# Weights' places freed batch by batch during the text queries, the first expert block ahead of the text's projection, the early routing spread

### Which function is being tuned?

```python
def reference(...):
    h = tok_ref(x, W, gamma)                            # patches @ W, layernorm without bias: (8, 256, 256)
    h = concatenate([h, txt_ref(x_txt, weight)], 1)     # ternary table 32000 x 256, scale from mean |weight|: (8, 288, 256)
    h = h + attn_ref(layernorm(h), W_DKV, W_UK, W_UV, W_UQ, W_O)
    h = h + ffn_ref(layernorm(h), ...)
    return h

def attn_ref(x, ...):
    c_kv = x @ W_DKV                                    # 64 latents
    k, v, q = c_kv @ W_UK, c_kv @ W_UV, x @ W_UQ        # heads of 16
    return (softmax(causal(q k^T / 4)) v) @ W_O

def ffn_ref(tgt, Wr, br, W1, b1, W2, b2, gamma, beta):  # E = 8, FF = 1024, D = 256
    logits = tgt @ Wr^T + br
    top_v, top_i = top_k(logits, 2)
    router_w = the softmax of top_v at top_i, 0 elsewhere
    o = relu(tgt @ W1[e]^T + b1[e]) @ W2[e]^T + b2[e]   # for every expert e
    return layernorm(tgt + sum_e router_w[e] * o, gamma, beta)
```

### What was edited?

- Keys and values of a batch now lie side by side (`k_b`, `v_b`), so that w2 of experts 2, 3 and 4 is loaded as soon as the text queries of the batches on that place are done (`KV_DONE`). The turned text probabilities `pt_txt` move from `region` to `scratch` (where `kx` was), `ptx` to the place of the query weights, `v_txt` and the text mask to `work` and `n1`. All of w1 is loaded by the end of attention; w2 of experts 5 and 1 stay behind the text, and b1 follows the early index.
- TensorE turns the rows of block 0 ahead of the last `text_weigh_text` and does its up product before the text's projection; block 1's turn and up product stand before the transposes of the text rows' norm. The 24 products with the identity (`idle_products(10)` and `(14)`) go.
- VectorE copies the w1 of blocks 0 and 1 before it adds up the last text context; the norm of the text rows follows in `text_end`.
- The early routing is cut up: `early_first` and `early_second` come one step sooner, the part of `early_ranks` that finds blocks of experts goes into the last attention batch, `early_weights` too, and slots, blocks and index stand elsewhere in the text. The late routing goes in other pieces between blocks 0 to 5.

```diff
-        W1_EARLY = (*range(O_PT // (DC * FF)), E - 1)
-        W1_MID = range(O_PT // (DC * FF), O_PTT // (DC * FF))
-        W1_LATE = range(O_PTT // (DC * FF), E - 1)
+        W1_EARLY = (*range(O_PT // (DC * FF)), E - 2, E - 1)
+        W1_MID = range(O_PT // (DC * FF), E - 2)
...
+        pt_txt = scratch[:, 8 * NI:16 * NI].rearrange("p (s h c) -> p s h c", s=2, h=2)
...
+        KV = 2 * T + 2 * D
+        kv = region[:, o:o + B * KV]
+        KV_DONE = [min(-(-(i + 1) * FC * D // KV), B) for i in range(4)]
...
         def tail_sp(sp):
-            sp.wait_ge(s_tS, 2 * B)
-            load_w2(sp, W2_ROWS, W2_KEYS)
             sp.wait_ge(s_tpv, B)
             sp.wait_ge(s_tpx, B)
-            load_w1(sp, W1_LATE)
-            sp.dma_start(b1_sb, b1).then_inc(s_lw1, 16)
-            load_w2(sp, W2_KEYS, E - 1)
+            load_w2(sp, 5, 6)
             sp.wait_ge(s_lge, B)
             sp.wait_ge(s_n2st, 16 * B)
             sp.wait_ge(s_acc, 16 * B)
-            load_w2(sp, 0, W2_ROWS)
+            load_w2(sp, 1, 2)
...
@@ SyncE, behind the table
             load_w1(sp, W1_EARLY)
-            load_w2(sp, E - 1, E)
+            load_w2(sp, E - 2, E)
             store_n2(B - 2)
             sp.wait_ge(s_pv, 6 * B)
             load_w1(sp, W1_MID)
+            load_w2(sp, 0, 1)
             sp.wait_ge(s_tw, 1)
             sp.dma_start(wt_early.rearrange("p (k t) -> p k t", k=TOP), top_w[:, :, 0:ET]).then_inc(s_wst, 16)
+            for i in range(2):
+                sp.wait_ge(s_tpv, KV_DONE[i])
+                load_w2(sp, 2 + i, 3 + i)
             store_n2(B - 1)
+            sp.wait_ge(s_tpv, KV_DONE[2])
+            load_w2(sp, 4, 5)
+
+            sp.wait_ge(s_idx, 3)
+            sp.dma_start(b1_sb, b1).then_inc(s_lw1, 16)
             tail_sp(sp)
...
@@ VectorE, the tail
             dve.wait_ge(s_lw1, 16 * (E + 1))
+            dve.wait_ge(s_tpv, B)
             weights_of(0, 0, True)
             weights_of(1, 1, True)
+            text_end()
+            weights_of(2, 0, False)
             dve.wait_ge(s_lg, B + 1)
...
             late_pick()
-            weights_of(2, 0, False)
-            late_ranks()
-            late_weights()
             dve.wait_ge(s_b2, 16)
             rows_out(0, 0, True)
             weights_of(3, 1, False)
-            late_hot(0)
+            late_weights()
+            late_ranks()
             rows_out(1, 1, True)
             weights_of(4, 0, False)
-            late_hot(1)
+            late_places()
             rows_out(2, 0, False)
             weights_of(5, 1, False)
+            late_hot(0)
+            late_hot(1)
+            rows_out(3, 1, False)
+            weights_of(6, 0, False)
             late_hot(2)
             late_hot(3)
-            rows_out(3, 1, False)
-            weights_of(6, 0, False)
+            rows_out(4, 0, False)
+            weights_of(7, 1, False)
             late_experts()
             late_index()
-            rows_out(4, 0, False)
-            for n in range(5, EB):
+            rows_out(5, 1, False)
+            for n in range(6, EB):
...
+            def text_end():
+                text_context(B // TG - 1)
+                after_attention(B)
+                router_logits(B - 1)
+                after_norm(B, n1)
...
@@ TensorE, the end of the text and the tail
+                if b == B + 1:
+                    pe.wait_ge(s_ttx, B)
+                    first_rows(pe)
                 if b >= 3:
                     text_weigh_text(b - 2)
+            first_up(pe)
             pe.wait_ge(s_tcx, B // TG)
...
-            pe.wait_ge(s_blk, 1)
-            rows_t(0, 0)
-            idle_products(10)
+            rows_t(1, 1)
+            up(1, 1, True)
             pe.wait_ge(s_n2, B + 1)
             transposes(n1, b_misc).then_inc(s_n2t, 1)
-            idle_products(14)
-            up(0, 0, True)
+            rows_t(2, 0)
             pe.wait_ge(s_n2te, B + 1)
...
-            rows_t(1, 1)
-            up(1, 1, True)
-            rows_t(2, 0)
-            late_prefix()
             pe.wait_ge(s_lw2, 16 * E)
             down(0, 0, True)
...
@@ VectorE, the attention batches
+                if b + 2 == B:
+                    early_first()
                 maxima(b, 0)
...
                 scan(b, ON_DVE[0])
+                if b + 1 == B:
+                    early_weights()
                 maxima(b, 1)
...
                 elif b + 2 == B:
-                    early_first()
+                    early_second()
                 else:
-                    early_second()
+                    early_blocks_of_experts()
...
             early_ranks()
+            early_experts()
             context(B - 1, 0, 0)
...
-                    if b <= 4:
-                        early_slots(b - 1)
-                    if b == 2:
-                        early_weights()
-                    if b == 3:
-                        early_experts()
-                    if b == 4:
-                        early_blocks()
...
+                if b in (1, 2, 4):
+                    early_slots((b + 2) // 2)
+                if b == 4:
+                    early_blocks()
+                if b == 6:
+                    early_index()
```

More of the change, by code:

```diff
@@ L95, in early_fusion_kernel @@
         oo = o
[L98 to L103, removed]
-        oz = region[:, oo:oo + 64].rearrange("p (a c) -> p a c", a=2)
[L105 to L115, removed]
+        vz = region[:, o:o + FC * D].rearrange("p (s a k d) -> p s a k d", s=2, a=2, k=2)
+        assert FC * D == 8 * D
+        o += FC * D
+        n2 = region[:, o:o + IT * D].rearrange("p (t d) -> p t d", t=IT)
+        n2_t = region[:, o + IT * D:o + IT * D + DC * NI].rearrange("p (k n) -> p k n", k=DC)
+        oo = o + IT * D + DC * NI
+        oz = region[:, oo:oo + 64].rearrange("p (a c) -> p a c", a=2)
+        v_last = region[:, oo + 64:oo + 64 + 2 * D].rearrange("p (k d) -> p k d", k=2)
+        assert oo + 64 + 2 * D <= o + FC * D
+        o += FC * D
+        KV = 2 * T + 2 * D
+        kv = region[:, o:o + B * KV]
+        assert (B - 1) * KV + 2 * T <= 4 * FC * D
+        k_b = [kv[:, b * KV:b * KV + 2 * T].rearrange("p (f t) -> p f t", f=2) for b in range(B)]
+        k_text = kv.rearrange("p (b x) -> p b x", b=B)[:, :, 0:2 * T].rearrange("p b (f t) -> p f b t", f=2)[:, :, :, NI:T]
+        v_b = [kv[:, b * KV + 2 * T:(b + 1) * KV].rearrange("p (k d) -> p k d", k=2) for b in range(B - 1)] + [v_last]
+        KV_DONE = [min(-(-(i + 1) * FC * D // KV), B) for i in range(4)]
+        o += 4 * FC * D
         hr = region[:, o:o + IT * D].rearrange("p (t d) -> p t d", t=IT)
-        o += IT * D
-        assert o <= E * DC * FF + (E - 1) * FC * D
         h_all = sb("h_all", [P, TILES, D])
@@ L208, in early_fusion_kernel @@
         n1 = carve(P, IT, D)
+        ptx = wq_sb.rearrange("p k d -> p (k d)")
+        v_txt = work[:, O_XT + 7 * NI:O_XT + 7 * NI + B * 64].rearrange("p (b f z) -> p b f z", b=B, f=2)
+        mask_t = n1[:, 0, 0:2 * NT].bitcast(BF16)
         mx = ctx_txt.rearrange("p f b n -> p f (b n)")
@@ L456, in tail_pool @@
                     pool.wait_ge(s_n2st, 16 * (B + 1))
-                if n + 3 < NBLK:
+                if n and n + 3 < NBLK:
                     gather(n + 3)
@@ L806, in idle_products, with block_rows, block_up, first_rows @@
                 nc.tensor.matmul(bk[:, 0:P], ident[:], ident[:], start=True, stop=True)
+        def block_rows(pe, n, par):
+            pe.wait_ge(s_xg[par], n // 2 * 16 + 16 if isinstance(n, int) else (n - par) * 8 + 16)
+            if not (isinstance(n, int) and n == 0):
+                pe.wait_ge(s_xgte, n)
+            for k in range(DC):
+                last = nc.tensor.transpose(xt_ps[:, k * P:k * P + P], xg[:, par, k * P:k * P + P], ident[:])
+            last.then_inc(s_xgt, 1)
+        def block_up(pe, n, par, first):
+            pe.wait_ge(s_xgte, n + 1)
+            pe.wait_ge(s_wcur, n + 1)
+            if not first:
+                pe.wait_ge(s_ht, n - 1)
+            for c in range(FC):
+                for k in range(DC):
+                    last = nc.tensor.matmul(hid[par][c // 4][:, c % 4 * P:c % 4 * P + P],
+                                            w1_cur[:, par, k, c * P:c * P + P], xg_t[:, k, :],
+                                            start=(k == 0), stop=(k == DC - 1))
+            last.then_inc(s_w1, 1)
+        def first_rows(pe):
+            pe.wait_ge(s_blk, 1)
+            block_rows(pe, 0, 0)
+        def first_up(pe):
+            block_up(pe, 0, 0, True)
         def tail_pe(pe, transposes):
+            def rows_t(n, par):
+                block_rows(pe, n, par)
+            def up(n, par, first):
+                block_up(pe, n, par, first)
             def late_prefix():
@@ L819, in late_rows @@
                 last.then_inc(s_ip, 1)
[L821 to L840, removed]
             def down(n, par, first):
@@ L884, in tail_pe @@
                 down(n, n % 2, n == 1)
+                if n == 3:
```

(135 more changed lines are left out.)

95 lines of the change are left out of this document (49 added, 46 removed).

### Where does the old version spend its time?

One profiled execution on the slowest core, in us unless ns is written; L12 is line 12 of the kernel. 1 busy time (PEld: TensorE's weight loads), 2 busy tenths in 40 slices (PEclk: granted clock), 3 DMA queues, 4 the chain that ended last, 5 costly groups with the idle time before them and its releaser, 6 DMA issues.

```text
span 685.8 us, 18039 instructions
## 1 busy us (share of the span) xinstructions
PE 615.0 (90%) x6992; PEld 507.2 (74%) x6993; DVE 367.6 (54%) x781; ACT 280.2 (41%) x710; POOL 267.2 (39%) x326
## 2 busy tenths in 40 slices
PE   8889999999998898989789899999999999999600
PEld 6556677676776675558789799999999999999600
DVE  5466787887878888534767323223223232232155
ACT  2656748668445253432223232332423323324123
POOL 6100203101030014442164677645545555455347
PEclk9999999999999998559999999999999999999955
DMA  7765674856310713049421212221222222222143
GB/s 244 259 221 190 215 232 167 284 173 247 108 49 2 278 58 162 33 153 409 134 39 24 39 33 38 38 38 31 38 39 32 41 34 38 38 31 38 20 151 128
DMA packets 38028, 77.64 MB, mean 113 GB/s; under 512 B 6512, under 2 KB 26160, under 8 KB 35792
## 3 DMA queue, kind: packets, MB, share of 16 engines
q1 hardware_dynamic: 28240, 65.23, 27.3%
q0 software_dynamic: 9728, 11.56, 10.3%
HBM read 62.98 MB, written 13.79 MB: 112 GB/s over the span
## 4 chain that ended last, share of the span: by engine, by line
PE 66%; DVE 9%; ACT 7%; issue 5%; DMA 4%; POOL 3%; DVEq 2%; POOLq 2%; SPq 1%; ACTq 0%
PE bank L851 19%; PE quad L837 19%; ACT region L1142 3%; DVE work L1311 2%; PE bank L1801 2%; PE bank L1679 2%; DMA region<-table 2%; PE bank L1779 2%; PE quad L1752 2%; PE quad L1719 2%; ACT region L1110 2%; PE bank L1933 2%; PE quad L1689 1%; PE bank L1792 1%; PE quad L1918 1%
## 5 line engine op out<-in xcount | busy, mean ns | idle before, releaser
L837 PEld LDWEIGHTS quad<-work,scratch 128*128 128x128 f32 x1376 | 160.2, 192 | 4.1 <-issue 1.3
L851 PE MATMUL bank<-region,work 128*128 x688 | 159.2, 386 | 3.2 <-ACT work L504 2.3
L837 PE MATMUL quad<-work,scratch 128*128 128x128 f32 x1376 | 160.7, 275 | 1.4 <-issue 0.9
L851 PEld LDWEIGHTS bank<-region,work 128*128 128x128 f32 x688 | 129.7, 193 | 20.7 <-issue 4.1
L443 POOL DMA_INDIRECT sum_rows<-work x43 | 82.7, 1923 | 119.3 <-DVE work L731 115.9
L728 DVE TENSOR_TENSOR work<-bank,work 128x256 f32<-128x256 f32 x43 | 18.3, 425 | 165.4 <-PE bank L851 163.5
L496 ACT ACTIVATE work<-bank 128x256 f32<-128x256 f32 x43 | 16.5, 383 | 217.4 <-PE bank L826 217.4
L504 ACT ACTIVATE work<-quad,scratch 128x128 f32<-128x128 f32 x344 | 93.1, 391 | 4.6 <-PE quad L837 4.6
L1311 DVE TENSOR_REDUCE work<-quad 128x4 f32<-128x1024 f32 (+1 forms) x48 | 56.5, 1220 | 19.3 <-PE quad L1715 14.7
L1142 ACT ACTIVATE region<-quad 128x1024 f32<-128x1024 f32 x48 | 46.7, 1029 | 31.9 <-PE quad L1752 30.1
L1110 ACT ACTIVATE region<-region 128x1000 f32<-128x1000 f32 x52 | 53.7, 1039 | 14.2 <-DMA region<-table 14.0
(11 more groups left out here) (279 smaller groups left out, 881.5 us busy)
## 6 DMA issues: line engine op xcount, KB each, us to landing
region<-table SPq DMA_DIRECT2D x64, 500.0 KB, 4.5
region<-w SPq DMA_DIRECT2D x16, 1024.0 KB, 12.4
region<-sum_rows SPq DMA_DIRECT2D x9, 256.0 KB, 4.8
work<-x_patches SPq DMA_DIRECT2D x8, 256.0 KB, 5.4
n_rows<-region SPq DMA_DIRECT2D x8, 256.0 KB, 3.2
sum_rows<-region SPq DMA_DIRECT2D x8, 256.0 KB, 3.6
out<-region SPq DMA_DIRECT2D x8, 256.0 KB, 2.2
early_rows<-region SPq DMA_DIRECT2D x4, 256.0 KB, 6.3
```

The source lines that it names most:

```text
L837: last = nc.tensor.matmul(hid[par][c // 4][:, c % 4 * P:c % 4 * P + P], w1_cur[:, par, k, c * P:c * P + P], xg_t[:, k, :], start=(k == 0), ...
L851: last = nc.tensor.matmul(y_ps[par][:, 0:D], h_t[:, par, c, :], w2_sb[:, e, c, :], start=(c == 0), stop=(c == FC - 1))
```

### What were the times without the change?

| | before |
|---|---|
| time, median of 3 runs | 685.3 us (682.9 to 687.7) |
| profiled execution, its own time | 688.09 us |
| its span | 685.8 us |
| TensorE matmuls busy | 615.0 us (90%) |
| VectorE busy | 367.6 us (54%) |
| ScalarE busy | 280.2 us (41%) |
| GpSimd busy | 267.2 us (39%) |
| share of the chain that ended last | TensorE 66%, VectorE 9%, ScalarE 7% |

### What was expected?

The prediction took the hand-over from text queries to expert blocks to bound the kernel, with TensorE the limit after it. Hand-over -8, blocks -2.5 and attention +1.5 gave -9, so 676 us, range 668 to 684.

### Faster or slower?

Run time went down by 1.4%.

The median went from 685.51 to 676.66 us (20 runs each; 682.32 to 690.72 before, 672.28 to 684.01 after), a ratio of 0.9859 with a 95% interval of 0.9836 to 0.9881. The ratios in this document are taken over fast executions alone (of the 20 after, one, at 684.01 us, was in the slower state), so they are not quite the quotients of the medians. The profiled execution after has a span of 678.1 us, before 685.8. TensorE's matmuls are busy for 603.9 us (89%), VectorE 366.6, ScalarE 280.7, GpSimd 266.1; the chain that ended last is TensorE's for 60%.

A forecast was written before the change was run, and what follows sets the result against it.

The forecast's parts named there:

- a hand-over 8 us shorter: From text queries to expert blocks: first down product at about 323 us instead of 330.91, 8 us earlier.
- blocks that lose 2.5 us less: Blocks 2 to 8: 2 to 3 us less lost to the late routing in smaller pieces, summed as -2.5.
- an attention 1.5 us longer: Last attention batches, VectorE 84% busy: some 4 us more of small early-routing operations cost 1.5 us.
- a text stage that hardly changes: The text's own stage: hardly any change claimed, with no term in the sum.
- the strongest way to the other side: Hand-over: without fillers TensorE's clock halves; with attention delays the first blocks stretch by 8 us, ending at about 687.
- the forecast's 9 us: Whole kernel: the sum -8 -2.5 +1.5 = -9 us, so 676 us.

### Why the forecast time was right and its sum was not

The forecast was 676 us, the measured median 676.66, and that is luck. The forecast was added up from a hand-over 8 us shorter, blocks that lose 2.5 us less, an attention 1.5 us longer and a text stage that hardly changes. Each of these four was off, and the errors cancelled: the hand-over and the blocks together won 2 us instead of 10.5, and the text won 8 that the forecast had put at nothing. (The text stage runs from the start of the last attention products to the end of the text's last products, the hand-over from there to the first down product, the blocks from there to the last matmul.)

**The main cause: the text's own stage.** Taking the early routing away from the start of the text makes that stage about 8 us shorter, and this is the whole gain. With the spread early routing alone on the kernel before, the time was 675.06 us (ratio 0.9846, 0.9794 to 0.9898); with the whole change, but the early routing in its old places, it was 684.54 (0.9981, 0.9947 to 1.0015). In the traces the text took 53.5 and 53.9 us in the two kernels with the old places and 43.7 to 45.9 in the six with the new ones, whatever else they had. The step of the forecast that failed is "the text's own stage should hardly change", which had put this term at nothing.

How it works is seen at the text's start before the change. Timeline of VectorE there (L1521 and L1510 to L1514 are early routing, L1556 copies turned probabilities, L1361 frees a bank that TensorE waits for):

```profile
262.31 0.67 DVE L1521 TENSOR_TENSOR work<-scratch 128x512 bf16<-128x512 f32 x1
262.90 1.01 DVE L1510 TENSOR_SCALAR scratch<-scratch 128x8 f32<-128x8 f32 x1
263.98 0.20 DVE L1512 RECIPROCAL work<-scratch 128x8 f32<-128x8 f32 x1
264.26 0.17 DVE L1514 TENSOR_TENSOR work<-scratch,work 128x8 f32<-128x8 f32 x1
264.34 0.68 DVE L1556 COPY region<-bank 128x512 f32<-128x512 f32 x1
264.94 0.75 DVE L1361 TENSOR_TENSOR h_all<-bank,h_all 128x256 f32<-128x256 f32 x2
```

And TensorE's in the same microseconds, the idle time before a row and its releaser in brackets:

```profile
264.18 0.66 PE L1933 MATMUL bank<-ident,scratch 128*128 128x128 f32 x4 [0.66 <-POOL scratch L1088]
265.83 0.41 PE L1946 MATMUL bank<-ident,scratch 128*128 128x128 f32 x2 [0.99 <-DVE h_all L1361]
...
266.30 0.71 PE L1918 MATMUL quad<-region,scratch 32*32 32x288 f32 x16
268.09 0.54 PE L1964 MATMUL bank<-region 128*32 128x64 f32 x16 [1.08 <-ACT region L1205]
268.56 1.11 PE L1933 MATMUL bank<-ident,scratch 128*128 128x128 f32 x4
```

ScalarE's exponentials wait there too, for the maxima that VectorE takes after these rows:

```profile
266.39 0.50 ACT L1196 ACTIVATE scratch<-quad,negm 128x288 f32<-128x288 f32 x1 [2.96 <-DVE negm L1543]
```

VectorE has hardly a gap in these rows; the routing's small operations stand ahead of what the others wait for. TensorE is busy for 3.26 of the 6 us from 263 to 269, and its clock goes from 1.00 to 0.50 (2.4 to 1.2 GHz) at about 268 us: the same four transposes take 0.66 us before and 1.11 after that. With the whole change but the early routing put back, the first two waits are there again (0.66 and 0.99 us) and the clock falls behind them; with the early routing spread, TensorE waits 0.29 and 0.75 us there after the change, and the clock stays at 1.00.

At half clock the text is TensorE-bound and a batch takes 6.9 us (27.8 us for the four between 269.75 and 297.52 us before the change); at full clock it takes 4.8 (19.1 us for the four between 263.17 and 282.26 after it). The sixth group of the text's score products, counted from the last attention products, splits the 8 us; first before, then after:

```profile
269.75 1.21 PE L1918 MATMUL quad<-region,scratch 32*32 32x288 f32 x16
```

```profile
269.70 0.71 PE L1963 MATMUL quad<-region,scratch 32*32 32x288 f32 x16
```

It stands 16.97 us behind the start of the text before (269.75 - 252.78) and 14.47 after (269.70 - 255.23). So 2.5 us are won by then, mostly as waits that are gone, and 5.5 behind it (36.9 us to the text's end before, 31.4 after), where the clock makes the difference. Near the end of the text the clock matters less: with the loads put back alone it held until 296 us instead of 285, and the text took 44.2 us instead of 45.9.

The Trainium skill, page "TensorE: Matmul & The Clock Gate", Part 1 ("The HAM clock gate"), says that the throttled level is the default and activity releases the full one. The trace agrees on the two levels: operations of one shape take one of two lengths, apart from those in which the clock changes. But inside the text before the change activity did not release it: the clock stayed at 0.50 until shortly before 306 us, though TensorE was busy for 36.44 of the 37 us from 269 on.

Two things are argued and not shown. That the waits bring the clock down is read from the order of events; no run changed them by anything but the routing's place, and waits alone do not decide it: TensorE waits 1.07 us once in the middle of the text in all six kernels with the spread routing, the clock falls 1 to 1.5 us behind that in three of them and 10 to 13 us behind it in the other three. And which of the moved pieces matters most is open: the early weights stand nearest to the waits, but no run moved them alone.

**The hand-over** was forecast 8 us shorter and became 5 us shorter (24.3 to 19.3). The order of events was as forecast, the first up product began 2 us after the text, but it took 6.66 us instead of 3.74, at half clock, and these 2.9 us are about what was missing. Half clock in the hand-over is what the forecast had named as the strongest way to the other side, for want of the fillers, the products with the identity. In all five kernels with the new order, which have no fillers, at least one of the first two up products ran at half clock in whole or in part (6.66 and 3.84, 3.81 and 5.44, 5.37 and 5.47, 6.12 and 5.47, 5.43 and 5.47 us); in the three with the old order and the fillers it was 3.74 and 3.84 each time. Whether the fillers made that difference is not shown. No run took them out alone, and they stood further back: in the trace of the whole change the clock is 1.00 from 299 to 301 us, TensorE then waits 1.96 us for VectorE's copy of the weights, and the up product behind this wait runs at 0.50, ahead of where the fillers had been. And the step does not pay in the end: with the old hand-over put back alone the kernel took 676.50 us, which can't be told from 676.66.

**The blocks** were forecast to lose 2.5 us less, because the late routing (the routing of all rows, which the blocks from 8 on need) comes in smaller pieces. They lost 2.9 us more. The step that failed: the smaller pieces stand further apart between the blocks, and so the late routing ends later. Its last operation on VectorE ended 42.8 us after the start of the first down product before the change and 51.2 us after it; counted from the end of the text it is 67.0 and 70.5 us, although the hand-over is 5 us shorter. Before the change GpSimd's gather for block 8 did not wait for it; after the change the gather waited 4.97 us. VectorE and GpSimd, first before, then after:

```profile
373.50 0.18 DVE L713 TENSOR_SCALAR work<-scratch 128x35 int32<-128x35 f32 x1
379.87 1.38 POOL L417 DMA_INDIRECT work<-n_rows,work  x1 [0.16 <-issue]
```

```profile
371.44 0.18 DVE L713 TENSOR_SCALAR work<-scratch 128x35 int32<-128x35 f32 x1
371.90 0.97 POOL L412 DMA_INDIRECT work<-n_rows,work  x1 [4.97 <-DVE work L713]
```

TensorE after the change: two products of the late routing wait for VectorE, then block 8's rows for their gather, and then a down product runs at half clock:

```profile
348.76 0.47 PE L856 MATMUL bank<-scratch 128*128 128x70 bf16 x9 [1.20 <-DVE scratch L588]
...
358.48 0.47 PE L856 MATMUL bank<-scratch 128*128 128x70 bf16 x9 [1.59 <-DVE scratch L588]
...
374.79 0.69 PE L818 MATMUL bank<-ident,work 128*128 128x128 f32 x2 [4.61 <-DMA work<-n_rows,work]
375.65 6.20 PE L869 MATMUL bank<-region,work 128*128 x16 [0.18 <-issue]
```

Before the change the same wait was shorter, and the down product behind it was slowed too:

```profile
383.15 0.44 PE L826 MATMUL bank<-ident,work 128*128 128x128 f32 x2 [2.13 <-DMA work<-n_rows,work]
384.02 5.40 PE L851 MATMUL bank<-region,work 128*128 x16 [0.43 <-issue]
```

From the first down product to block 8's, TensorE's waits add up to 5.2 us before and 8.3 after, which is about the 2.9. Counted from the end of the text, block 8's rows begin at 73.7 us with the new hand-over (374.79 - 301.10) and at 74.0 with the old one put back (373.82 - 299.81): with the pieces in their new order, what the hand-over wins is waited away by block 8. With the late routing in its old order again, GpSimd's gather no longer waited for it and the wait of block 8's rows was 2.06 us, but TensorE waited 5.01 us for the late routing ahead of the first down product instead, and the kernel took 680.35 us.

**Freeing the weights' places** pays only for the new hand-over. With the loads put back alone the first up product waited 10.25 us for the last weights and the kernel took 685.33 us (ratio 1.0003); with the loads early and the old hand-over it took 676.50, no better than the 675.06 of the spread early routing on the old places.

**The attention** was forecast 1.5 us longer for the routing that moves into it. It cost nothing there: from TensorE's turning of the maxima of batch 5 to the start of the last attention products, a stretch with all the pieces that move into the attention, it was 68.97 us before (183.81 to 252.78) and 68.67 after (186.56 to 255.23). The step that failed: a VectorE busy for 84% was taken to be the limit, but in this stretch it did 1.8 us more work (57.38 against 55.60) in the same time; its gaps took the pieces. The 2.4 us by which the profiled attention ended later were there by batch 5 (186.56 against 183.81). With the late routing alone put back, which leaves the start as it is, the last attention products began at 251.5 us, so the start moves by more than this without any change to it. Whether the changed kernel starts late more often is open: in five of its six profiled variants the last attention products began at 254.3 us or later, in the two kernels with the old buffers at 250.2 and 252.8.

So in the profiled executions the forecast's 9 us were 5 us of hand-over, 3 of them given back behind it, 8 us that it had put at zero, and a start that was 2.4 us later.

### What carries over to other kernels?

A stage of small matmuls with full-looking engines can run at half clock because of a few microseconds at its start: read the granted clock by stretch, and where it falls look at which engine's side work (here small routing operations on VectorE) stands ahead of what TensorE waits for. Work taken off such a place can change the pace of the whole stage that follows. A chain that is spread in smaller pieces between other work ends later: ask what waits for its last piece (here the gather of block 8). And where a forecast time is met, hold its terms against the stages before trusting its sum.

### What did the runs show of the hardware that was not expected?

- The clock at the start differs between executions with the same instructions: the granted clock of the first 50 us was 0.90 in the whole change and 1.00 with only its late routing put back, which start alike, and the last attention products then began at 255.2 and 251.5 us. A difference of 3 us between two single profiles can be this alone. It may be part of why 20 runs of one kernel spread from 672 to 684 us: the time goes with the mean granted clock of the execution (0.963 in the four at 672.3 to 673.5 us, 0.947 in the three at 680.5 to 681.1).
- An operation of 128x8 elements on VectorE took 1.01 us at the text's start (262.90 us before the change), where others of its size took 0.17; GpSimd was under way with its products of the probabilities from 262.47 to 264.13. The same instruction took 1.01 us again with the early routing put back, with GpSimd under way, and 0.16 us where the spread routing has it in the attention, with GpSimd idle (after the change at 231.80 us). The Trainium skill, page "SBUF — State Buffer", section "SBUF: two separate sides", says that VectorE and GpSimd share a pair of ports that one of them holds for a whole instruction while the other is blocked, where the VectorE operation works in a two-port mode or reads two operands from SBUF. The rows agree with that; no run moved GpSimd's work alone.
